# An attention and MLP layer with the projection folded into the next weights, the decay scanned on full rows, and issue lists in smaller pieces

**Profiler page.** The page is one execution under the profiler, slowest core; times in us unless marked ns, Lnnn a source line. Parts: engine busy times, 40 slices in busy tenths (PEclk is TensorE's granted clock), DMA queues, the critical chain, the costliest instruction groups (busy, mean ns, idle before and its releaser), DMA issues.

```text
span 1015.9 us, 30614 instructions
## 1 busy us (share of the span) xinstructions
PE 884.7 (87%) x13648; PEld 626.0 (62%) x13696; DVE 683.1 (67%) x1208; ACT 475.6 (47%) x906; POOL 271.9 (27%) x270
## 2 busy tenths in 40 slices
PE   3854998999989998999899998999989998896684
PEld 3543675677567675677567665677656675665443
DVE  3338577747875778757884787757865778746384
ACT  1211544563546553663555543563546454562452
POOL 2410053032700552042700561042700543022000
PEclk9865998999989998999989997999979997998788
DMA  7003000001000000001000000001000000000000
GB/s 286 1 4 110 1 21 3 5 2 42 1 4 4 21 21 3 5 1 42 2 4 3 22 22 3 4 2 42 1 3 5 21 1 3 4 2 21 1 0 21
DMA packets 11043, 19.27 MB, mean 19 GB/s; under 512 B 672, under 2 KB 8992, under 8 KB 10656
## 3 DMA queue, kind: packets, MB, share of 16 engines
q1 hardware_dynamic: 10912, 17.32, 5.0%
HBM read 13.13 MB, written 4.19 MB: 17 GB/s over the span
## 4 chain that ended last, share of the span: by engine, by line
PE 68%; DVE 9%; POOL 9%; ACT 7%; issue 6%; DMA 1%; SPq 0%; POOLq 0%; DVEq 0%; ACTq 0%
PE pf L410 6%; PE pf L411 6%; PE pf L412 6%; PE pg L529 4%; PE pf L639 4%; PE pf L582 4%; PE pf L655 4%; PE pf L656 3%; POOL xn L1224 3%; PE pg L557 3%; PE pg L478 3%; PE pg L410 3%; PE pf L640 3%; PE pg L411 3%; PE pg L412 3%
## 5 line engine op out<-in xcount | busy, mean ns | idle before, releaser
L332 POOL TENSOR_TENSOR idle<-K 128x1 f32<-128x1 f32 x39 | 10.9, 280 | 687.7 <-DVE mv L1138 453.0
L410 PE MATMUL pf<-W_hi,R 128*128 128x256 f32 x384 | 127.0, 331 | 4.1 <-DVE R L1021 2.2
L582 PE MATMUL pf<-y2T,W 128*128 128x512 f32 x256 | 117.7, 592 | 0.0
L1128 DVE SCALAR_TENSOR_TENSOR R<-xn,R 128x512 fp32r<-128x512 f32 x128 | 85.3, 690 | 42.2 <-ACT R L843 27.9
L843 ACT ACTIVATE R<-xn 128x512 fp32r<-128x512 f32 x128 | 79.2, 630 | 73.6 <-DVE xn L1120 60.1
L412 PE MATMUL pf<-W_hi,R 128*128 128x256 f32 x384 | 107.7, 280 | 0.0
L411 PE MATMUL pf<-W_lo,R 128*128 128x256 f32 x384 | 107.6, 280 | 0.0
L1120 DVE SCALAR_TENSOR_TENSOR xn<-pf,W,h2T 128x512 f32<-128x512 f32 x128 | 90.9, 745 | 13.8 <-PE pf L656 10.6
L410 PEld LDWEIGHTS pf<-W_hi,R 128*128 128x128 f32 x384 | 72.4, 189 | 23.8 <-DVE R L1021 10.5
L1016 DVE TENSOR_TENSOR kT<-h2T 128x512 f32<-128x512 f32 x64 | 53.5, 836 | 38.4 <-ACT h2T L785 38.3
L411 PEld LDWEIGHTS pf<-W_lo,R 128*128 128x128 f32 x384 | 72.5, 189 | 10.0 <-issue 10.0
(11 more groups left out here) (196 smaller groups left out, 1998.7 us busy)
## 6 DMA issues: line engine op xcount, KB each, us to landing
xin<-x SPq DMA_DIRECT2D x8, 512.0 KB, 3.8
out<-x SPq DMA_DIRECT2D x7, 512.0 KB, 2.9
y2T<-v SPq DMA_DIRECT2D x3, 512.0 KB, 4.3
W<-w SPq DMA_DIRECT2D x1, 1073.5 KB, 10.8
Qx<-s SPq DMA_DIRECT2D x1, 1024.0 KB, 7.0
BA<-a SPq DMA_DIRECT2D x1, 832.0 KB, 8.6
K<-c SPq DMA_DIRECT2D x1, 567.0 KB, 5.0
Sm<-s SPq DMA_DIRECT2D x1, 512.0 KB, 11.6
```

Of the source, the lines that this page charges most:

```text
L410: mm(out_, a, b, start=start, stop=False, skip_group_check=True)
L582: last = mm(pf[1 + m % 2][:, :], wfc[:, kk, m * P:(m + 1) * P], y2T[:, kk, :], start=(kk == 0), stop=(kk == 1))
L1128: V.scalar_tensor_tensor(Rr(3 + q % 2), whole[:, q % 2, :], 0.0, R[:, q % 3, :], ALU.max, ALU.subtract).then_inc(f_dve, 1)
```

**Starting point.**

| | before |
|---|---|
| median of three runs | 1021.05 us (1020.78 to 1022.59) |
| profiled execution, its time / its span | 1017.69 us / 1015.9 us |
| granted TensorE clock, mean | 0.921 |
| TensorE matmul busy (share of the span) | 884.7 us (87%) |
| VectorE busy | 683.1 us (67%) |
| ScalarE busy | 475.6 us (47%) |
| GpSimd busy | 271.9 us (27%) |
| chain of work that ended last | PE 68%, DVE 9%, POOL 9%, ACT 7%, issue 6% |
| TensorE's longest waits in the waits view | "issue" before the small products L529 15.2 us, L498 14.4 us, L548 7.9 us, L514 7.3 us |

**Task.**

```python
q = (x @ Wq.T).reshape(b, t, h, d)          # h = 16 heads of d = 16
...
surprise = jax.nn.sigmoid(jnp.maximum(x @ Wm1.T + bm1, 0.0) @ Wm2.T + bm2)
decay = 1.0 - surprise
...
def step(state, inp):
    qt, kt, vt, dt, gt = inp
    state = state * dt[..., None, None] + gt[..., None, None] * (kt[..., :, None] * vt[..., None, :])
    yt = jnp.einsum('bhd,bhde->bhe', qt, state)
    return (state, yt)
...
y = y @ Wproj.T
yn = _rms_norm(y)
mlp = jnp.square(jnp.maximum(yn @ Wfc.T, 0.0)) @ Wcp.T
return y + mlp
```

**Modification.** Three things are changed.

1. The projection is no longer applied before the MLP's first layer. In the first block TensorE multiplies the two weight matrices once (`fold`), and the result and the projection are split in two parts. The attention output is split as well (`yh`, `yl`); the MLP's first layer reads it directly, as three rounded products, and the projected value is made directly with tokens on the partitions, also as three rounded products, where before four fp32 products made it with channels on the partitions and eight transposes turned it.
2. The running decay: before, 16 partitions (one for each head) held it, and two fp32 products with a constant copied it to 128 partitions. Now the logits come out of TensorE on 128 partitions (`wm2` is repeated), ScalarE makes the decay with a sigmoid of the negated logit, with one zero slot ahead of each chunk, and VectorE runs two scans over 128 x 528.
3. The parts are cut about half as large (F1a and F1b for F1, GQ0 to GQ3 for GQ0 and GQ1, GI0 to GI7 for GI0 to GI3, and so on), and all four lists are written anew. The outputs of the attention lie in another order in PSUM, so that they are evicted by halves of chunks. The staging of the weights in the first block uses other buffers, two of the pieces are split earlier, and the gates are set up later.

```diff
-    ("wproj", 128, 2 * C), ("bm1", 64, 1), ("bm2", 16, 1), ("wfc", 128, 2 * FF),
+    ("bm1", 64, 1), 
...
+        WF = [sb(f"WF{a}", [P, 2, FF]) for a in range(2)]
+        WP = [sb(f"WP{a}", [P, 2, C]) for a in range(2)]
+        wfc, wproj = [rounded(t_[:, :, :]) for t_ in WF], [rounded(t_[:, :, :]) for t_ in WP]
...
-        ORDER_PE = ["F1", "G0a", "F2", "G0b", "G1", "F3a", "G2", "F3b", "F4", "G3", "F5", "G5", "F6", "G6a", "G6b",
-                    "F7", "F8", "GQ0", "GQ1", "F9", "X0", "Y0", "X1", "GU0", "Z0", "Y1", "X2", "GU1", "Z1", "Y2",
-                    "X3", "GI0", "Z2", "Y3", "X4", "Z3", "Y4", "GI1", "GS", "X5", "GI2", "Z4", "Y5", "X6", "Z5", "Y6",
-                    "GI3", "X7", "Z6", "GJ0", "Y7", "Z7", "X8", "GJ1", "F20", "G11", "G13", "F21", "G14"]
...
+        ORDER_PE = ["F1a", "G0a", "G0b", "F1b", "F2a", "F2b", "G1", "F3a", "F3b", "G2a", "G2b", "F4", "G3", "F5a",
+                    "G5", "F5b", "G6a", "F6", "G6b", "F7", "F8", "GQ0", "GQ1", "GQ2", "GQ3", "F9", "X0", "Y0", "GU0",
+                    "X1", "GU1", "Z0", "Y1", "X2", "Z1", "GU2", "Y2", "GU3", "X3", "GI0", "GI1", "Z2", "Y3", "X4",
+                    "GI2", "GI3", "Z3", "GS", "Y4", "X5", "Z4", "Y5", "GI4", "GI5", "X6", "Z5", "Y6", "GI6", "GI7",
+                    "X7", "Z6", "GJ0", "Y7", "GJ1", "Z7", "X8", "GJ2", "GJ3", "F20a", "G11", "F20b", "G13", "F21a",
+                    "F21b", "G14"]
...
+            def fold(tiles):
+
+                for t in tiles:
+                    h, f = FOLD[t]
+                    for kk in range(2):
+                        last = mm(pf[(2 + t) % 4][:, :], proj_raw[:, 1, kk, h * P:(h + 1) * P], fc_raw[kk][:, f * BLK:(f + 1) * BLK],
+                                  start=(kk == 0), stop=(kk == 1))
+                    last.then_inc(fold_pe, 1)
...
-                    mm(pg[1][0:HEADS, :], w("wm2")[0:HID, :], m1s[0:HID, :], start=True, stop=True).then_inc(g_pe, 1)
...
+                    for h in range(2):
+                        mm(pg[1 + h][:, :], wm2[:, h * P:(h + 1) * P], m1s[:, :], start=True, stop=True).then_inc(g_pe, 1)
...
-                if part == "G5":
-                    pe.wait_ge(g_dve, done(G_DVE, n, "P"))
-                    pe.wait_ge(g_act, done(G_ACT, n, "gt"))
-                    for h in range(2):
-                        mm(pg[1 + h][:, :], selP[h], Pf[:, :], start=True, stop=True).then_inc(g_pe, 1)
...
                 if part == "G13":
-                    pe.wait_ge(g_act, done(G_ACT, n, "yT1"))
-                    for h in range(2):
+                    if first(n):
+                        pe.wait_ge(proj_split, 2)
+                    pe.wait_ge(g_dve, done(G_DVE, n, "yl1"))
+                    for i in range(NT):
+                        t_ = slice(i * P, (i + 1) * P)
                         for kk in range(2):
-                            last = mm(pg[2 + h][:, :], wproj[:, kk, h * P:(h + 1) * P], hT[:, kk, :],
-                                      start=(kk == 0), stop=(kk == 1))
-                        last.then_inc(g_pe, 1)
-                if part == "G14":
-                    pe.wait_ge(g_act, done(G_ACT, n, "y2T1"))
-                    for i in range(NT):
-                        for h in range(2):
-                            last = tr(pg[i // 2][:, (i % 2) * C + h * P:(i % 2) * C + (h + 1) * P],
-                                      y2T[:, h, i * P:(i + 1) * P])
+                            last = thrice(pg[2 + i // 2][:, (i % 2) * C:(i % 2 + 1) * C], yh[kk][:, t_], yl[kk][:, t_],
+                                          wproj[0][:, kk, :], wproj[1][:, kk, :], i % 2 == 0 and kk == 0, i % 2 == 1 and kk == 1)
...
                         for kk in range(2):
-                            last = mm(pf[1 + m % 2][:, :], wfc[:, kk, m * P:(m + 1) * P], y2T[:, kk, :],
-                                      start=(kk == 0), stop=(kk == 1))
+                            m_ = slice(m * P, (m + 1) * P)
+                            last = thrice(pf[1 + m % 2][:, :], wfc[0][:, kk, m_], wfc[1][:, kk, m_], yh[kk], yl[kk],
+                                          kk == 0, kk == 1)
...
+                    for h in range(2):
+                        act.wait_ge(g_pe, done(G_PE, n, f"zf{h}"))
+                        A(df[:, h, :, 1:CH + 1], pg[1 + h][:, :].rearrange("p (c t) -> p c t", c=NC), ACT.Sigmoid,
+                          scale=-1.0).then_inc(g_act, 1)
...
+                    for a in range(2):
+                        A(rounded(chunked(YH, a)), outputs(a), ACT.Copy).then_inc(g_act, 1)
...
+                if part == "G11":
+                    before(n, f_pe, F_PE, "fc7")
+                    for a in range(2):
+                        dve.wait_ge(g_act, done(G_ACT, n, f"yT{a}"))
+                        V.tensor_tensor(rounded(chunked(y2T, a)), outputs(a), chunked(YH, a), ALU.subtract).then_inc(g_dve, 1)
...
+                    for h in range(2):
+                        dve.wait_ge(g_act, done(G_ACT, n, f"df{h}"))
+                        V.tensor_tensor_scan(Pf[:, h].rearrange(whole_row), df[:, h].rearrange(whole_row), k("unit"), 0.0, ALU.mult, ALU.add).then_inc(g_dve, 1)
```

More of the change, by code:

```diff
@@ L115, in k @@
             return K[0:parts, at:at + cols]
-        wproj = w("wproj").rearrange("p (k m) -> p k m", k=2)
-        wfc = w("wfc").rearrange("p (k m) -> p k m", k=2)
         ident = k("ident")
-        selP = [k("selP")[:, a * P:(a + 1) * P] for a in range(2)]
+        wm2 = w("wm2")
         def rounded(ap):
@@ L243, in build @@
         relu, square = h2T, hT
+        YH = sb("YH", [P, 2, BLK])
+        yh, yl = [rounded(YH[:, h, :]) for h in range(2)], [rounded(y2T[:, h, :]) for h in range(2)]
+        fc_raw = [t_[:, :, :].rearrange("p a t -> p (a t)") for t_ in (y2, xin[1])]
+        proj_flat = Sx[:, :, :, :].rearrange("p a e c -> p (a e c)")[:, 0:4 * C]
+        proj_raw = proj_flat.rearrange("p (a k m) -> p a k m", a=2, k=2)
         pg_all = ctx.enter_context(nc.psum_tensor("pg", [P, 4, BLK], f32))
@@ L255, in build @@
         split_done = sem("split_done")
+        fc_loaded, proj_loaded, proj_split = sem("fc_loaded"), sem("proj_loaded"), sem("proj_split")
+        fold_pe, fold_act, fold_dve = sem("fold_pe"), sem("fold_act"), sem("fold_dve")
+        FOLD = [(h, f) for h in range(2) for f in range(2)]
         attn_loaded, attn_split = sem("attn_loaded"), sem("attn_split")
@@ L368, in _ @@
             for i, (src, buf, _, _, after) in enumerate(PIECES):
-                if i == 3:
+                if i == 2:
+                    sp.wait_ge(fold_pe, 4)
+                if i == 5:
+                    sp.wait_ge(split_done, 2 * 2 + 2)
                     load_x(0, 1)
@@ L462, in emit @@
                     pe.wait_ge(g_dve, done(G_DVE, n, "kv3"))
-                    for h, bank in ((0, 3), (1, 0)):
+                    for h, bank in ((0, 0), (1, 1)):
+                        if h:
+                            pe.wait_ge(g_act, done(G_ACT, n, "df0"))
                         for i in range(NT):
@@ L466, in emit @@
                         last.then_inc(g_pe, 1)
-                if part == "G5":
-                    pe.wait_ge(g_dve, done(G_DVE, n, "P"))
-                    pe.wait_ge(g_act, done(G_ACT, n, "gt"))
-                    for h in range(2):
-                        mm(pg[1 + h][:, :], selP[h], Pf[:, :], start=True, stop=True).then_inc(g_pe, 1)
+                if part == "G3" and first(n):
+                    pe.wait_ge(proj_loaded, 16)
+                    pe.wait_ge(fc_loaded, 32)
+                    fold(range(2))
                 if part in ("G6a", "G6b"):
@@ L480, in emit @@
                     if part == "G6b" and first(n):
[L481 to L488, removed]
+                        fold(range(2, 4))
+                if part[0:2] == "GQ":
                     if part == "GQ0":
@@ L492, in emit @@
                         carry_wait(nc.tensor)
-                    for ih in range(4 * int(part[2]), 4 * int(part[2]) + 4):
+                    for ih in range(2 * int(part[2]), 2 * int(part[2]) + 2):
                         i, h = ih // 2, ih % 2
@@ L500, in emit @@
                                           Qx[32 * r:32 * r + 32, h, :, t0:t0 + CH], start=True, stop=True)
-                    if part == "GQ1":
+                    if part == "GQ3":
                         last.then_inc(g_pe, 1)
-                if part in ("GU0", "GU1"):
+                if part[0:2] == "GU":
+                    if part == "GU0" and first(n):
+                        pe.wait_ge(gate_loaded, 16)
+                        pe.wait_ge(fold_dve, 2)
+                        for b in range(BATCH):
+                            for a in range(2):
+                                for kk in range(2):
+                                    last = mm(pf[2 + b][:, a * C:(a + 1) * C], silu_bc[:, kk, b, :],
+                                              wgate[:, kk, a * C:(a + 1) * C], start=(kk == 0), stop=(kk == 1))
```

(102 more changed lines are left out.)

156 lines of the change are left out of this document (77 added, 79 removed), and 24 rows, old and new, of tables (ORDER_ACT, ORDER_DVE, ORDER_POOL).

**Outcome.** Change in run time: -2.5%.

The changed kernel took 993.4 us as the median of four runs (986.91 to 997.41); run beside it, the kernel before took 1021.82 us. The ratio is 0.9748, with a 95% interval of 0.9711 to 0.9785: 2.5% or 26 us faster (the two medians by themselves lie 28 us apart). The profiled execution took 991.33 us with a span of 989.5 us, against 1017.69 us and 1015.9 us.

The account below looks back on a forecast made before the run. TensorE was taken to set the pace in the steady blocks: 1021 us less 35 for cheaper products, plus 3 for the folding, less 4 for idle time filled by smaller pieces, gives 985 us, range 967 to 1003 us.

Parts of the forecast that it names:

- its main reason: Steady blocks: TensorE, busy 112.5 of 120 us, sets the pace; savings there come off nearly in full.
- TensorE's saving per block of 512 tokens: MLP's first layer, projection and decay together save 4.4 us per block, 35 us in eight blocks.
- first MLP layer: 16 products per block, each as three rounded products (0.705 us) instead of one fp32 (0.84 us), save 2.2 us.
- projection: Projection with its transposes, 4.2 us per block, becomes 24 products of 256 columns, 2.8 us: 1.4 us saved.
- decay: Of the decay's three fp32 products per block two are left, saving 0.8 us.
- the smallest term: Smaller pieces may fill a little of TensorE's 7.5 us idle per 120 us: 0.5 us per block, 4 us.
- added work on ScalarE and VectorE hides: In the steady blocks, what the change adds to these two engines should mostly hide behind TensorE.
- the folding: In the start, eight fp32 products once, 6.7 us, and VectorE splits, partly in TensorE's gaps: counted as 3 us.
- The way to the other side that was named: TensorE waits some 5.5 us per block for the new subtraction and delayed sigmoids, fold exposed: 1037 us; slower's chance 0.07.

**Why the prediction was right, and where it missed.**

The forecast of 985 us, with a range of 967 to 1003 us, held the measured 993.4 us, and its main reason was right: TensorE sets the pace, and cheaper products come off the time. The main cause of the measured gain is that price. Six rounded products per tile of the MLP's first layer take 1.40 us where two fp32 products took 1.68 us; with this layer alone put back to fp32, the time was 0.9967 of the kernel before instead of 0.9748, so 22 us of the 26 us gain hang on it, 19 us of them by the products' own spacing (0.30 us for each of 64 tiles). The Trainium skill, "FP8 and Floating Point Precision", section "TensorE Precision Notes", says that true fp32 takes four passes through the array; with a rounded product counted as one pass, the trace comes out somewhat below that, 0.84 us against 0.235 us for 512 columns, 3.6 times.

Point by point:

- TensorE's saving per block of 512 tokens was forecast as 4.4 us (first MLP layer 2.2, projection 1.4, decay 0.8). The traces show 2.4, 1.0 and 1.1 us, 4.5 us together. The terms shifted a little among each other, and the sum held.
- The step that failed is the smallest term: that the smaller pieces fill 0.5 us of TensorE's idle time per block, and that added work on ScalarE and VectorE hides. TensorE's idle time grew by 1.6 us per pass instead, from 51.7 to 63.1 us in seven passes: 11.4 us more, where the forecast had 3.5 us less. The largest part is one wait, 16.9 us in all where it was 0.3 us: the new list lets ScalarE copy the decay's chunk ends ahead of the encoder's sigmoids, behind VectorE's two longer scans. With these copies moved behind the sigmoids, and nothing else changed, the wait fell to 7.1 us and the kernel took 0.9582 of the time before, 17 us less than the changed kernel. So the step had the wrong sign, and this place is worth more than the whole distance between 985 and 993 us.
- The start was counted as 3 us longer for the folding, and is 1.3 us shorter (104.8 to 103.5 us). With the new decay alone it was 98.7 us, so that by these profiles the decay gives 6 us there and all else that the change does in the start, the fold and the splits among it, costs about 5. The forecast had 0.8 us for the decay there, and no term for the 0.4 us per pass by which TensorE's other work fell (4.9 us in all against the 4.5 us of the three terms). These made up for part of the idle time, so it is in part luck that the sum came within 10 us.
- The way to the other side that was named, a wait of TensorE behind the new subtraction of the attention output, is real, though the wait stands elsewhere: with the new computation in the old lists the subtraction stood on VectorE ahead of the rest of the experts' sum, TensorE waited 2.7 us per pass for that rest, and the kernel was 15 us slower than before. The new lists avoid it, by one place on VectorE: with the subtraction moved behind the experts' rest, the old lists came to 0.9909 from 1.0151.
- That the new order is needed at all was not foreseen. The forecast gave the smaller pieces 4 us. The same computation in the old order is 41 us slower than the changed kernel, and few places account for it: that subtraction on VectorE, and the squares of the MLP on VectorE, which the old list holds behind a normalisation that waits for GpSimd. With these two and one place on ScalarE moved, the old lists reached 0.9626 of the time before. The place on ScalarE, when it was added to the first, made the time longer by 8 us, since the wait for the squares only moved; the two places on VectorE without it were not run.

**What to carry to other kernels.**

Work that is taken off the bounding engine may have been covering waits; follow each removed product to the next wait behind it, and see which engine must now be early there. A fixed order of issue is part of the computation: when a part that was empty on an engine gets work, or one that was short gets long, its place in that engine's list has to be looked at anew, above all where it waits for a slower neighbour. Price an operation from start to start in the timeline, over a whole repeat where kinds of products alternate, and an order from the waits that it leaves.

**What the runs showed of the hardware.**

- A wait of TensorE can cost more than its length. With the new computation in the old lists TensorE was busy 1.08 of the 4.20 us up to the end of a 2.75 us wait; its products behind the wait started 0.42 us apart, and 0.23 us apart some 3 us later. The view of stretches of that run shows the granted clock (column behind POOL) in the three, 0.97, 0.50 and 1.00; 0.50 is 1.2 GHz and 1.00 is 2.4 GHz:

```profile
200.00:204.20 4.20, 1.08 (x102) 0.87 (x90) 1.89 (x3) 1.38 (x3) 0.00 (x0) 0.97 0.02 4
204.30:206.90 2.60, 2.60 (x6) 2.10 (x7) 0.00 (x0) 0.93 (x2) 0.00 (x0) 0.50 0.00 0
207.40:211.00 3.60, 3.60 (x27) 3.38 (x26) 2.00 (x3) 3.50 (x6) 0.00 (x0) 1.00 0.01 2
```

  The Trainium skill, "TensorE: Matmul & The Clock Gate", section "What's actually happening", names the same two states, and says that the clock's gate follows how busy the array has been; the trace agrees. Half clock took 78.5 us of the seven passes in the profile before, 64.0 us in the changed kernel's, and 100.1 us with the old lists. When the MLP's squares were then moved ahead of the normalisation on VectorE, with the two other places moved already, TensorE's idle time fell by 22.0 us and the run time by 37 us, with 75.1 us at half clock instead of 110.0.
- The granted clock also differs between executions of one kernel: of the four runs of the changed kernel the one at 0.938 took 986.91 us, and the one at 0.916 took 997.41 us. A difference in half clock between two single profiles holds some of this.
- The price of an fp32 product is not all in its own place in the timeline. With a rounded product behind it, a pair of fp32 products takes 1.32 us from start to start, less than 2 x 0.84 us, and that first rounded product then stands 0.52 us ahead of the next one, where others lie 0.12 us apart. Read over a whole tile of the two layers, 3.13 us with the fp32 pair and 2.83 us with six rounded products, an fp32 product costs 0.15 us more than three rounded ones.
